# Two attention loops written out, with first scores, class scores and turned maxima in three PSUM banks in turn

## The chip, the cores and the metric

The kernel runs on one core of one Trainium2 chip. The metric is the device time of one execution in microseconds (us), lower is better; a state of the kernel is timed in several executions, and their median is taken. One more execution is profiled.

## The reference

Four images of 512 tokens, 256 features each, pass through: an attention of 16 heads of 16 features without mask ("tok"); a class token put ahead of each image (513 tokens); a causal attention with rotary positions ("rot"); a mixture of experts that takes two of eight experts per token; a causal attention that keeps the 32 largest scores of each row ("top"); and a second mixture of experts. The change touches the first two attentions alone. Cut to these:

```python
logits = einsum('bhqd,bhkd->bhqk', q, k) / sqrt(16)        # tok, 512 x 512 for each head
attn   = softmax(logits)
vals   = einsum('bhqk,bhkd->bhqd', attn, v)
...
h = concatenate([cls_tok, h], axis=1)                      # 513 tokens
scores = einsum('bnqh,bnkh->bnqk', rope(q), rope(k)) / 4   # rot
scores = where(causal, scores, finfo.min)
attn   = softmax(scores); ctx = einsum('bnqk,bnkh->bnqh', attn, v)
```

## The kernel before, in words

The function `attend` computes one attention for four images and four groups of four heads: 16 steps, one for each image and group. Each step computes its scores twice. The **first scores** have queries on the partitions (line 671): a step has 16 units, unit u being tile u // 4 of 128 queries and head u % 4; 512 keys wide in tok, and 128, 256, 384 or 512 wide in rot, with a mask product on top (line 674). VectorE takes each row's maximum of each unit (line 829, negated). Once the 16 maxima of a step are there, GpSimd splits them into two bf16 parts (lines 602 and 604), TensorE turns them with four transposes (`turn_neg`, line 694), ScalarE copies the turned rows out (`neg_copy`, line 798), and SyncE moves them by two DMAs (line 567) to two more rows of the queries. The **second scores** have keys on the partitions (line 705, eight pairs of heads a step, mask at line 708) and so come with the maximum already taken off; ScalarE takes their exponential (line 808), and TensorE multiplies them with the values (line 719, four blocks, V(0) to V(3) a step). ScalarE copies the result out (line 811), TensorE turns it back (`turn_back`, line 727), and VectorE divides by the row sums (`finish`, lines 862 and 865 in tok, 853, 856 and 858 in rot). In rot the class token is the first key: its 16 columns of scores are computed apart (`score_cls`, line 684), and VectorE copies (line 836) and compares them (line 843).

The order on each engine is written by hand. Within step s TensorE works on the second scores and values of s and, between them, on first scores ahead of it: 16 slots of one unit, laid out by `FIRST_PASS` (line 69), with the unit counter starting at `AHEAD` = 8, so that slots 0 to 7 hold units 8 to 15 of step s + 1, and slots 8 to 15 units 0 to 7 of step s + 2. In order a step is: slot 0, second scores (0,0), in rot the class scores, slot 1, (0,1), slot 2, `turn_back`, slot 3, (1,0), slot 4, (1,1), slot 5, V(0), slots 6 and 7, (2,0), slot 8, (2,1), slot 9, V(1), slots 10 and 11, (3,0), slot 12, (3,1), slot 13, V(2), slot 14, V(3), slot 15. `turn_neg` stands ahead of unit 16 + `TURN_AT`: slot 10 in tok, slot 12 in rot. Step 0 has its own layout (`OPENING`, line 71), in which only two units of step 1 are computed ahead of it, and 22 within it.

PSUM has eight banks here: four for the second scores, two for the first scores, which alternate (a unit waits at line 669 for the maximum of the unit two before it), one for the values, and one that class scores and turned maxima share (`ps_cls`, lines 502 and 503). V(0) of step s waits for `finish` of step s - 1 (line 717), since both use the one bank of values; `finish` stands on VectorE behind four maxima of its step (`FINISH_AFTER`).

`over_steps` (line 542) emits eight of the 16 steps: step 0, a hardware loop of three passes over four steps, and three steps at the end. TensorE, ScalarE and VectorE use it; GpSimd and SyncE have all steps written out. A barrier stands at each stage's end (line 99).

## Time and profile before

| | before |
|---|---|
| median of 3 executions | 1893.8 us (1891.9 to 1897.65) |
| the profiled execution | 1901.32 us |
| its span, first to last instruction | 1899.6 us |
| PE (TensorE) busy | 1475.5 us, 78% |
| DVE (VectorE) busy | 1371.4 us, 72% |
| ACT (ScalarE) busy | 829.4 us, 44% |
| POOL (GpSimd) busy | 655.8 us, 35% |
| mean granted TensorE clock | 0.821 of full speed |
| tok attention, first score to last step's copy | 66.5 to 299.4 us |
| rot attention, first class score to last step's copy | 421.0 to 634.5 us |

The profiled execution took 1.7 us more than its span, and 7.5 us more than the median. PE is a matmul on TensorE, PEld its weight load, which overlaps the matmul ahead; a busy share is time in which the profile shows an instruction at work. A matmul's own duration in the records includes its latency, so the distance between the starts of two matmuls that follow at once tells better what one costs. In rows with "x5" the first number is the start and the second the time that all five together took; in square brackets is the idle time of that engine before the row, and whose completion ended it.

### The profile page before, as it was taken

The page shows a single profiled execution, that of the slowest core. Times are in us where ns is not written, and L with a number is a line of the kernel's source. Part 1 is how long each engine was busy: PE and PEld are TensorE (multiplying, and loading weights), DVE is VectorE, ACT ScalarE, POOL GpSimd, SP SyncE. Part 2 cuts the span into 40 slices and gives each one's busy share as a digit, 9 for nine tenths or more (in the row PEclk, how much of TensorE's full clock was granted, in tenths as well). Part 3 has the DMA queues.
Part 4 walks back from the last instruction along what each step waited for, and adds up shares of the span by engine and source line. Part 5 has one row for each costly group of instructions (what it writes and reads, how often), then busy time and mean ns, then how long its engine had stood idle before and what let it go on. Part 6 is the DMA issues. An engine that isn't in the chain of part 4 may idle for free. (4 is left out here: it accounts for less than half of the span.)

```text
span 1899.6 us, 35421 instructions
## 1 busy us (share of the span) xinstructions
PE 1475.5 (78%) x10564; PEld 871.1 (46%) x10565; DVE 1371.4 (72%) x4508; ACT 829.4 (44%) x2060; POOL 655.8 (35%) x1242
## 2 busy tenths in 40 slices
PE   7699998978999859999874776676667667676666
PEld 4133334544444535666552444454455444454454
DVE  5578785555666572111156999999998999999994
ACT  2266665214555422222244444454545554454441
POOL 3300000351221112333301444554555555555550
PEclk9599999988999859999985677767777777767767
DMA  6312115251221520111044012101030012200000
GB/s 167 96 51 63 55 34 181 64 130 41 66 65 39 232 100 27 45 36 44 24 161 128 10 29 65 40 6 30 10 100 11 9 29 51 81 2 12 1 1 13
DMA packets 72649, 111.72 MB, mean 59 GB/s; under 512 B 8940, under 2 KB 58278, under 8 KB 71724
## 3 DMA queue, kind: packets, MB, share of 16 engines
q1 hardware_dynamic: 68748, 101.44, 18.4%
q0 software_dynamic: 3744, 8.42, 1.4%
q8 instruction: 71, 1.16, 0.3%
q14 instruction: 86, 0.70, 0.1%
HBM read 73.86 MB, written 37.52 MB: 59 GB/s over the span
## 5 line engine op out<-in xcount | busy, mean ns | idle before, releaser
L1789 DVE MATCH_REPLACE8 top_left<-top_next,top_left 128x65 f32<-128x65 f32 (+15 forms) x768 | 322.1, 427 | 0.0
L1784 DVE MAX8 top_next<-top_left 128x8 f32<-128x65 f32 (+15 forms) x768 | 300.7, 432 | 0.1
L1223 POOL TENSOR_TENSOR top_e<-top_e,top_left 128x33 f32<-128x33 f32 (+3 forms) x254 | 188.9, 766 | 202.4 <-DVE top_left L1789 202.3
L1510 ACT ACTIVATE top_e<-top_ps_s,top_neg_max 128x129 f32<-128x129 f32 (+15 forms) x256 | 125.6, 491 | 192.4 <-POOL top_neg_max L1688 183.4
L829 DVE TENSOR_REDUCE tok_less<-tok_ps_s 128x1 f32<-128x512 f32 x256 | 163.6, 686 | 50.2 <-PE tok_ps_s L671 49.2
L829 DVE TENSOR_REDUCE rot_less<-rot_ps_s 128x1 f32<-128x128 f32 (+3 forms) x256 | 118.9, 487 | 69.5 <-PE rot_ps_s L674 66.2
L1353 PE MATMUL top_ps_pt<-ident,top_e 128*128 128x128 f32 x640 | 141.0, 349 | 31.6 <-issue 19.7
L2660 DVE TENSOR_TENSOR moe_hid<-moe_act_gate,moe_ps_h 128x512 f32<-128x512 f32 x39 | 26.8, 688 | 164.3 <-ACT moe_act_gate L2621 164.3
L808 ACT ACTIVATE tok_et<-tok_ps_st 128x1024 f32<-128x1024 f32 x128 | 125.9, 1023 | 43.0 <-PE tok_ps_st L705 42.7
L2560 PE MATMUL moe_ps_h<-moe_w,moe_rows_t 128*128 x312 | 143.0, 602 | 0.3 <-DVEq L2489 0.3
L1522 ACT ACTIVATE top_prob_t<-top_ps_pt 128x128 f32<-128x128 f32 (+3 forms) x256 | 104.5, 432 | 73.1 <-PE top_ps_pt L1353 72.6
L1353 PEld LDWEIGHTS top_ps_pt<-ident,top_e 128*128 128x128 f32 x640 | 102.2, 181 | 59.0 <-issue 49.0
L1771 DVE MAX8 top_raw<-top_ps_s 128x8 f32<-128x129 f32 (+15 forms) x256 | 100.7, 433 | 26.9 <-PE top_ps_s L1338 26.7
L808 ACT ACTIVATE rot_et<-rot_ps_st 128x1024 f32<-128x1024 f32 (+3 forms) x128 | 86.2, 698 | 62.0 <-PE rot_ps_st L708 61.8
L1448 PE MATMUL top_ps_x<-gate_x_t,gate_wi 128*128 128x128 f32 (+1 forms) x512 | 93.5, 354 | 22.0 <-ACT top_next_va L1576 8.0
L671 PE MATMUL tok_ps_s<-tok_ks,tok_qs 96*128 96x512 bf16 x256 | 98.2, 415 | 15.3 <-DVEq L890 7.2
L1367 PE MATMUL top_ps_pv<-top_prob_t,top_vs 128*32 128x128 f32 x1280 | 67.0, 355 | 54.5 <-ACT top_prob_t L1522 54.1
L1779 DVE MATCH_REPLACE8 top_left<-top_e 128x129 f32<-128x129 f32 (+15 forms) x256 | 107.5, 427 | 0.1
L1688 POOL TENSOR_SCALAR top_neg_max<-top_raw 128x1 f32<-128x1 f32 x256 | 53.5, 214 | 154.9 <-DVE top_raw L1771 151.0
L1336 PE MATMUL top_ps_s<-top_ks,top_qs 96*32 96x1 bf16 (+7 forms) x1024 | 76.8, 318 | 34.9 <-DMA top_ks<-k_parts 23.7
L1448 PEld LDWEIGHTS top_ps_x<-gate_x_t,gate_wi 128*128 128x128 f32 x512 | 87.4, 266 | 29.7 <-issue 25.8
L2505 POOL DMA_INDIRECT moe_ys<-moe_y,row_to x38 | 38.6, 1016 | 144.9 <-DVE moe_y L2666 144.9
(389 smaller groups left out, 3237.7 us busy)
## 6 DMA issues: line engine op xcount, KB each, us to landing
moe_w<-in_moe_w SPq DMA_DIRECT2D x3, 4096.0 KB, 22.2
last_xs<-zeros SPq DMA_DIRECT2D x1, 5120.0 KB, 21.5
moe_got<-moe_ys SPq DMA_DIRECT2D x8, 512.0 KB, 6.5
top_vs<-v_by_position SPq DMA_DIRECT2D x16, 256.0 KB
k_parts<-rot_parts SPq DMA_DIRECT2D x16, 192.4 KB, 3.2
rot_ks<-k_parts SPq DMA_DIRECT2D x16, 192.4 KB
top_ks<-k_parts SPq DMA_DIRECT2D x16, 192.4 KB
q_parts<-tok_parts SPq DMA_DIRECT2D x16, 192.0 KB, 2.9
```

Of the source, the lines that this page charges most:

```text
L808: act.activation(et[:, kt % 2, 2 * pr:2 * pr + 2, q_from(kt):], ps_st[:, 2 * pr:2 * pr + 2, q_from(kt):], ACT.Exp).then_inc(exp_ok, 1)
L829: dve.tensor_reduce(less[:, g % 2, u:u + 1], ps_s[:, u % 2, 0:keys(qt)], AX_X, ALU.max, negate=True).then_inc(max_ok, 1)
L1223: eng.tensor_tensor(e[:, U % KEPT, 0:w], e[:, U % KEPT, 0:w], left[:, U % 4, 0:w], ALU.subtract).then_inc(prob_ok, 1)
L1353: mm = pe.transpose(ps_t[:, U % 2, ch * P:ch * P + P], e[:, U % KEPT, ch * P:ch * P + P], c.ident[:, :])
L1448: mm = pe.matmul(out[:, i * P:i * P + r], gate_wi[:, ch, f * P:f * P + P], x_t[:, ch, 0:r], start=ch == 0, stop=ch == DC - 1)
L1510: act.activation(e[:, U % KEPT, 0:keys(U)], row(U), ACT.Exp, bias=neg_max[:, U % 4:U % 4 + 1]).then_inc(e_ok, 1)
L1522: act.activation(prob_t[:, m % 2, 0:J + 1, :, QS * (U % 4):QS * (U % 4) + QS], ps_t[:, U % 2, 0:P * (J + 1)].rearrange("p (c h q) -> p c h ...
L1771: dve.max(raw8[:, U % 4, :], row(U)).then_inc(max_ok, 1)
L1779: dve.match_replace(left[:, U % 4, 0:w], e8[:, U % 4, :], e[:, U % KEPT, 0:w], 0.0).then_inc(pick, 1)
L1784: dve.max(next8[:, U % 2, step // 2, :], left[:, U % 4, 0:keys(U)]).then_inc(pick, 1)
L1789: ins = dve.match_replace(left[:, U % 4, 0:w], next8[:, U % 2, step // 2 - 1, :], left[:, U % 4, 0:w], 0.0)
L2560: mm = pe.matmul(ps_h[:, k % 2, half, :], rows_t[:, k % 2, ch, :], w1[:, ch, bass.ds(e, 1), half * S:half * S + S].rearrange("p a n -> p ( ...
```

## The change

The three compute engines' loops over steps are written out, all 16 steps. The two banks of first scores and the shared bank of class scores and turned maxima become one ring of three: every unit, every block of class scores and every block of turned maxima takes the next bank, after a wait for the reader of what stood there three users before (the maximum, the copy of the class scores, or the copy of the turned maxima). In rot the counter starts at 10 rather than 8: slots 0 to 5 hold units 10 to 15 of step s + 1 and slots 6 to 15 units 0 to 9 of step s + 2, and `turn_neg`, still ahead of unit 20, comes to stand at slot 10. VectorE copies the class scores right behind the maximum of slot 0 rather than ahead of that of unit 15. Ahead of step 0, after `turn_neg(0, 0)`, the units of step 1 from 2 up to `ahead` are computed, and step 0 is laid out as all others. Waits that counted from 2 (`max_ok`) count from 0.

```diff
-OPENING = ((2, 1, 2), (1, 2, 1, 1), (2, 1, 1, 2), (1, 1, 2, 1))
-AHEAD = 8
+SCORE_BANKS = 3
+AHEAD = {False: 8, True: 10}
 BEGUN = 2
 TURN_AT = {False: 2, True: 4}
...
+    ahead = AHEAD[causal]
     turn_at = units + TURN_AT[causal]
...
-        ps_s = c.psum(st, f"{tag}_ps_s", [P, 2, S])
+        ps_s = c.psum(st, f"{tag}_ps_s", [P, SCORE_BANKS, S])
         ps_pv = c.psum(st, f"{tag}_ps_pv", [P, S])
-        ps_cls = c.psum(st, f"{tag}_ps_cls", [P, S])
-        neg_t = ps_cls[:, :].bitcast(BF16)[0:NEG_PARTS * HG, S:]
...
-        def over_steps(eng, step):
-            step(0, 0, False, True, True)
-            with eng.Fori(0, B - 1) as b:
-                for g in range(1, G + 1):
-                    step(b, g, True, True, True)
-            for g in range(1, G):
-                step(B - 1, g, True, g + 1 < G, g + 2 < G)
+        def over_steps(step):
+            for n in range(steps):
+                step(n // G, n % G, n > 0, n + 1 < steps, n + 2 < steps)
+
+        bank_of, users = {}, []
+
+        def take_bank(pe, use, n):
+            if len(users) >= SCORE_BANKS:
+                used, count = users[-SCORE_BANKS]
+                pe.wait_ge({"unit": max_ok, "cls": cls_out, "neg": nt_out}[used], count)
+            bank_of[use, n] = len(users) % SCORE_BANKS
+            users.append((use, n + 1))
+            return ps_s[:, bank_of[use, n], :]
+
+        def neg_bank(n):
+            return ps_s[:, bank_of["neg", n], :].bitcast(BF16)[0:NEG_PARTS * HG, 0:S]
...
-                    pe.wait_ge(max_ok, b * (G * units) + (g * units + u + 1))
+                    out = take_bank(pe, "unit", (b * G + g) * units + u)
...
 (score_cls)
+                out = take_bank(pe, "cls", b * G + g)
...
 (turn_neg)
                 pe.wait_ge(neg_ok, b * G + (g + 2))
-                if not (isinstance(b, int) and b == 0 and g == 0):
-                    pe.wait_ge(nt_out, b * G + g)
+                take_bank(pe, "neg", b * G + g)
...
 (step of TensorE)
-                first = isinstance(b, int) and b == 0 and g == 0
-                counts = OPENING if first else plan
-                at = [BEGUN if first else AHEAD]
+                at = [ahead]
...
             turn_neg(0, 0)
-            over_steps(pe, step)
+            score_units(0, 1, range(BEGUN, ahead))
+            over_steps(step)
...
 (step of VectorE)
-                begun = BEGUN if first else AHEAD
                 if more:
-                    maxima(b, g + 1, range(begun, begun + FINISH_AFTER))
+                    maxima(b, g + 1, range(ahead, ahead + plan[0][0]))
+                    if causal:
+                        cls_maxima(b, g + 1)
+                    maxima(b, g + 1, range(ahead + plan[0][0], ahead + FINISH_AFTER))
                 if before:
                     finish(b, g - 1)
                 if more:
-                    maxima(b, g + 1, range(begun + FINISH_AFTER, units - 1))
-                    if causal:
-                        cls_maxima(b, g + 1)
-                    maxima(b, g + 1, range(units - 1, units))
+                    maxima(b, g + 1, range(ahead + FINISH_AFTER, units))
                 if more2:
                     maxima(b, g + 2, (0,))
                 if more and causal:
                     take_lower(b, g + 1)
                 if more2:
-                    maxima(b, g + 2, range(1, AHEAD))
+                    maxima(b, g + 2, range(1, ahead))
...
-            maxima(0, 1, range(1, BEGUN))
-            over_steps(dve, step)
+            maxima(0, 1, range(1, ahead))
+            over_steps(step)
```


## Rows read from the trace of the kernel before

**Rows 1.** busy us of PE, PEld, DVE, ACT, POOL by stretch; granted clock, DMA share, GB/s

```profile
150.00:200.00 50.00, 47.65 (x277) 15.75 (x271) 39.92 (x67) 33.62 (x39) 4.12 (x12) 1.00 0.20 58
...
500.00:550.00 50.00, 45.75 (x489) 24.60 (x487) 32.94 (x85) 26.53 (x45) 10.62 (x28) 1.00 0.27 64
```

**Rows 2.** waits, first attention, 120 to 280 us: total, times, longest

```profile
PEld tok_ps_s L671 <- DVE tok_less L829: 66.5, 132, 0.8
```

**Rows 3.** waits, causal attention, 460 to 610 us

```profile
PEld rot_ps_s L671 <- DVE rot_less L829: 30.8, 61, 0.8
...
PE rot_ps_st L705 <- DMA rot_qs<-rot_neg_rows: 9.2, 12, 0.8
```

**Rows 4.** timeline of ScalarE: start, us, line, operation, idle before and its releaser

```profile
105.36 0.60 ACT L811 ACTIVATE tok_pv_rows<-tok_ps_pv 128x512 f32<-128x512 f32 x1 [1.74 <-PE tok_ps_pv L719]
...
158.32 0.60 ACT L811 ACTIVATE tok_pv_rows<-tok_ps_pv 128x512 f32<-128x512 f32 x1 [1.54 <-PE tok_ps_pv L719]
...
171.52 0.60 ACT L811 ACTIVATE tok_pv_rows<-tok_ps_pv 128x512 f32<-128x512 f32 x1 [1.54 <-PE tok_ps_pv L719]
...
277.51 0.60 ACT L811 ACTIVATE tok_pv_rows<-tok_ps_pv 128x512 f32<-128x512 f32 x1 [1.52 <-PE tok_ps_pv L719]
...
452.46 0.60 ACT L811 ACTIVATE rot_pv_rows<-rot_ps_pv 128x512 f32<-128x512 f32 x1 [0.56 <-PE rot_ps_pv L719]
...
613.57 0.60 ACT L811 ACTIVATE rot_pv_rows<-rot_ps_pv 128x512 f32<-128x512 f32 x1 [0.79 <-PE rot_ps_pv L719]
```

**Rows 5.** timeline of one step of the first attention, TensorE and VectorE

```profile
185.01 3.17 DVE L829 TENSOR_REDUCE tok_less<-tok_ps_s 128x1 f32<-128x512 f32 x5 [0.62 <-PE tok_ps_s L671]
...
188.49 0.42 DVE L865 TENSOR_TENSOR ctx<-tok_ps_pv,tok_rden 128x256 f32 x1
...
189.06 1.07 PE L719 MATMUL tok_ps_pv<-tok_et,tok_vs 128*32 128x512 f32 x8 [0.30 <-ACT tok_et L808]
...
190.06 0.60 PE L671 MATMUL tok_ps_s<-tok_ks,tok_qs 96*128 96x512 bf16 x2
...
190.50 0.60 PE L705 MATMUL tok_ps_st<-tok_qs,tok_ks 98*128 98x512 bf16 x2
...
191.23 0.39 PE L671 MATMUL tok_ps_s<-tok_ks,tok_qs 96*128 96x512 bf16 x1
```

**Rows 6.** timeline of one step of the causal attention

```profile
537.43 0.59 ACT L798 ACTIVATE rot_neg_rows<-rot_ps_cls 8x512 bf16<-8x512 bf16 x1 [1.49 <-PE rot_ps_cls L694]
...
540.51 0.39 PE L705 MATMUL rot_ps_st<-rot_qs,rot_ks 98*128 98x512 bf16 x1 [0.76 <-DMA rot_qs<-rot_neg_rows]
...
544.30 0.42 DVE L858 TENSOR_TENSOR rot_raw<-rot_ps_pv,rot_cls_part 128x256 f32<-128x256 f32 x1
...
544.87 1.07 PE L719 MATMUL rot_ps_pv<-rot_et,rot_vs 128*32 128x512 f32 x8
...
547.10 0.23 PE L671 MATMUL rot_ps_s<-rot_ks,rot_qs 96*128 96x128 bf16 x1 [0.17 <-DVE rot_less L829]
...
548.78 0.23 PE L671 MATMUL rot_ps_s<-rot_ks,rot_qs 96*128 96x128 bf16 x1
...
549.35 0.39 PE L694 MATMUL rot_ps_cls<-ident_bf,rot_neg 128*8 128x128 bf16 x4
```

**Rows 7.** timeline of the two openings, first second-scores of step 0

```profile
83.84 1.03 PE L705 MATMUL tok_ps_st<-tok_qs,tok_ks 98*128 98x512 bf16 x2 [3.42 <-DMA tok_qs<-tok_neg_rows]
...
435.98 0.61 PE L705 MATMUL rot_ps_st<-rot_qs,rot_ks 98*128 98x512 bf16 x1 [2.58 <-DMA rot_qs<-rot_neg_rows]
```

**Rows 8.** busy time by stretch of the two openings, columns as in rows 1

```profile
100.00:102.00 2.00, 2.00 (x11) 0.89 (x11) 1.93 (x4) 0.91 (x2) 0.00 (x0) 0.76 0.00 0
...
444.00:446.00 2.00, 2.00 (x12) 0.39 (x4) 0.19 (x1) 0.00 (x0) 0.00 (x0) 0.57 0.00 0
...
421.80:431.40 9.60, 7.79 (x35) 2.36 (x32) 7.43 (x18) 0.00 (x0) 3.57 (x5) 0.50 0.27 73
```

**Rows 9.** instruction transfers, 450 to 500 us: queue, packets, MB, share

```profile
q8 instruction: 4, 0.07, 0.6%
```

More of the change, by code:

```diff
@@ L592, in negate @@
             def negate(s):
-                pool.wait_ge(max_ok, 2 + units * (s + 1))
+                pool.wait_ge(max_ok, units * (s + 1))
                 low = less[:, s % 2, :]
@@ L748, in scores @@
                         at[0] += 1
-                scores(counts[0][0])
+                scores(plan[0][0])
                 second(b, g, 0, 0)
@@ L753, in step @@
                     score_cls(b, g + 1)
-                scores(counts[0][1])
+                scores(plan[0][1])
                 second(b, g, 0, 1)
-                scores(counts[0][2])
+                scores(plan[0][2])
                 if before:
                     turn_back(b, g - 1)
-                for kt, (n0, n1, n2, n3) in enumerate(counts[1:]):
+                for kt, (n0, n1, n2, n3) in enumerate(plan[1:]):
                     scores(n0)
@@ L767, in step @@
                 values(b, g, NQ - 1)
-                scores(units + AHEAD - at[0])
+                scores(units + ahead - at[0])
             if causal:
@@ L788, in cls_exp @@
                 act.wait_ge(sc_ok, b * G + (g + 1))
-                if not (isinstance(b, int) and b == 0 and g < 2):
+                if not (b == 0 and g < 2):
                     act.wait_ge(fin_ok, b * G + g)
@@ L795, in neg_copy @@
                 act.wait_ge(nt_mm, b * G + (g + 1))
[L796 removed]
+                if not (b == 0 and g == 0):
                     act.wait_ge(neg_in, b * (G * STEP_NEGS) + g * STEP_NEGS)
[L798 removed]
+                act.activation(neg_rows[:, :], neg_bank(b * G + g), ACT.Copy).then_inc(nt_out, 1)
             def step(b, g, before, more, more2):
@@ L818, in _ @@
                 cls_exp(0, 0)
-            over_steps(act, step)
+            over_steps(step)
         @block.vector
@@ L825, in maxima @@
                     qt = u // HG
-                    if u == 0 and not (isinstance(b, int) and b == 0 and g == 0):
+                    if u == 0 and not (b == 0 and g == 0):
                         dve.wait_ge(neg_ok, b * G + g)
                     dve.wait_ge(s_mm, b * (G * units) + (g * units + u + 1))
-                    dve.tensor_reduce(less[:, g % 2, u:u + 1], ps_s[:, u % 2, 0:keys(qt)], AX_X, ALU.max, negate=True
+                    bank = bank_of["unit", (b * G + g) * units + u]
+                    dve.tensor_reduce(less[:, g % 2, u:u + 1], ps_s[:, bank, 0:keys(qt)], AX_X, ALU.max, negate=True
                                       ).then_inc(max_ok, 1)
@@ L833, in cls_maxima @@
                 dve.wait_ge(cls_mm, b * G + (g + 1))
-                if not (isinstance(b, int) and b == 0 and g < 2):
+                if not (b == 0 and g < 2):
                     dve.wait_ge(sc_ok, b * G + (g - 1))
-                dve.tensor_scalar(cls_less[:, g % 2, :], ps_cls[:, 0:units], -1.0, None, ALU.mult).then_inc(cls_out, 1)
+                dve.tensor_scalar(cls_less[:, g % 2, :], ps_s[:, bank_of["cls", b * G + g], 0:units], -1.0, None, ALU.mult).then_inc(cls_out, 1)
             def take_lower(b, g):
-                dve.wait_ge(max_ok, b * (G * units) + (g * units + units + 2))
+                dve.wait_ge(max_ok, b * (G * units) + (g * units + units))
                 dve.wait_ge(cls_out, b * G + (g + 1))
```

16 lines of the change are left out of this document (7 added, 9 removed).

## The prediction

> **What bounds the kernel now.** Read the busy times by stretch first [rows 1]. Each attention stage ends in a barrier, so what it gains reaches the end of the kernel; the stretches from 150 and from 500 us show what limits it. TensorE is busy 47.65 and 45.75 of 50 us, VectorE only 39.92 and 32.94. But a record of TensorE includes latency, so "busy" isn't yet "full". The waits tell more: in tok the weight loads of first scores waited 66.5 us for maxima, 132 times in about twelve steps [rows 2]; in rot they waited 30.8 us, and the second scores 9.2 us for the DMA that brings the turned maxima, once in each of twelve steps [rows 3]. A weight load that waits costs only what is left after the matmul ahead of it, so the sizes must come from the timeline. Last, ScalarE's copy of the values at the end of each step gives the period [rows 4]: tok (277.51 - 105.36) / 13 = 13.24 us, rot (613.57 - 452.46) / 13 = 12.39 us. The first step of each is an opening of its own, on a TensorE at 1.2 GHz.
>
> **Tok, steady steps.** On TensorE two first scores take 0.44 us up to the next second score (190.06 to 190.50), 0.22 each; a pair of second scores then takes 0.43 us and would end at 190.93, but the next unit starts at 191.23 [rows 5]. That is 0.30 us of waiting for a bank. It happens three times a step in the same form: before slots 1, 8 and 12. The third bank removes all three. The one at slot 1 is not a gain, though: V(0) waits for `finish`, and `finish` is VectorE's. VectorE runs five maxima from 185.01 in 3.17 us (0.634 each), then `finish`, which ends at 188.49 + 0.42 = 188.91; V(0) starts at 189.06 [rows 5]. Its five maxima begin after the score behind V(3), at a point that no bank moves, since VectorE was idle 0.62 us before it. So V(0) keeps its place, and of 0.90 us the step gets 0.60. Next limits: slot 12 stands three places behind the turned maxima in the ring and now waits for ScalarE's copy of them. That copy starts 0.2 us after the transposes and takes 0.59 us; TensorE has two units and a pair of second scores to do meanwhile, 0.44 + 0.43 = 0.87 us, which just covers it. V(3) follows its exponentials within 0.1 us. I take 0.58 us a step, bounds 0 (the copy's wait comes in full) and 0.90 (V(0) earlier too), and 13 x 0.58 = 7.5 us.
>
> **Rot, steady steps.** Here the step closes on a chain, not on an engine: turned maxima, copy, DMA, second scores (0,0) of the next step. The copy starts at 537.43 and the second score at 540.51, 3.08 us later, 0.76 us of it TensorE idle [rows 6]. Now `turn_neg` moves from slot 12 to slot 10. In the new step, from second score (0,0) as zero:
> - to V(0): before 544.87 - 540.51 = 4.36. `finish` now stands behind two maxima of 384 and two of 512 keys instead of four of 384, and behind the class copy of 0.17: up to 0.43 us later. It ended at 544.30 + 0.42 = 544.72 and V(0) followed at once, so it counts; part lies in VectorE's idle time around the DMA wait. I take 4.56 (bounds 4.36 and 4.79).
> - V(0) to the end of V(1), where 548.78 starts: before 3.91. Two bank waits go: 0.33 ahead of 547.10 (the mask product before it started at 546.71 and streams 0.06) and one like it of 0.21 ahead of the next unit. Slots 6 and 7 shrink from 512 to 128 keys, 0.27 to 0.125 us each. 3.91 - 0.54 - 0.29 = 3.08.
> - the four transposes: 0.32. The maxima they need are ready: unit 15 is now at slot 5, ahead of V(0), where it was at slot 7.
> - to the copy 0.19, and the chain's 3.08: 3.27.
> Sum 4.56 + 3.08 + 0.32 + 3.27 = 11.23 us. What TensorE has to do behind the transposes (ten blocks: five pairs of slots and scores, V(2), V(3), each at its width) comes to about 3.0 us, and slot 12 waits some 0.2 for the copy, so engine and chain meet at the same time. Of 12.39 I take off 1.18 us a step, 13 x 1.18 = 15.3 us; bounds 0.6 (only the earlier turn pays) and 1.7 (TensorE's sum of 10.6 us alone). The last two steps have fewer units and wait for the same chain: 0.7 us together.
>
> **The openings.** Second scores began at 83.84 and 435.98, after 3.42 and 2.58 us of idle TensorE behind the DMA [rows 7]. Six units of step 1 in tok (0.65 us each on VectorE, 4 us) go into that wait, and eight, mostly narrow, in rot. Step 0 took 105.36 - 83.84 = 21.5 and 452.46 - 435.98 = 16.5 us. The granted clock was at its lower level, 0.50, until within the stretches 100 to 102 and 444 to 446; their means, 0.76 and 0.57, put the rise at 101.0 and 445.7 [rows 8], 17.2 and 9.7 us into the steps. At 2.4 GHz the work of these would be 17.2 / 2 + 4.3 = 12.9 and 9.7 / 2 + 6.8 = 11.65 us. Tok loses six units of 0.22: 11.6; rot loses units 4 to 10 and gains two, net 0.9: 10.75. With x us at the lower level the time is that plus x / 2. In tok TensorE had idle pieces up to the rise and now has none, as in rot; I take the nearer row's x = 9.7 for both: 16.4 (saves 5.1) and 15.6 (saves 0.9). Bounds: x = 17.2 and x = 5 in tok, 1.3 and 7.4 us saved; 0 and 3 in rot. Ahead of them, in the first 16 maxima of rot, VectorE was busy 7.43 of 9.60 us [rows 8]: three banks let it run through, at most 2.2 us; the loads of the later steps still drain in the DMA queue then, so I take 1.5. In tok the same could give 0.9; there the loads drain until shortly before 83.84, so I take 0.
>
> **Writing out.** The steps on either side of a loop return are like the others: 158.32 to 171.52 is 13.20 us [rows 4]. So the returns cost nothing to remove. The Trainium skill ("Runtime: NRT & Kernel Launch", Instruction fetch mechanics) says that a taken branch breaks the sequential prefetch and can force a fetch before execution goes on. By that rule two returns in each stage, each at the price of the nearest small transfer (3.08 us), would give 12 us more, 1851 us; the trace disagrees, and the sum leaves it out. What writing out adds is code to fetch: in the first pass of the rot loop four packets of 16 KB came for TensorE in 50 us [rows 9], at periods equal to the later passes', in which none came. I price it at 0, with the bound below. Register arithmetic of the loops' waits goes; it isn't seen in a wait, 0.
>
> **Sum.** 7.5 + 15.3 + 0.7 + 5.1 + 0.9 + 1.5 = 31.0 us off. The profiled execution would go from 1901.3 to 1870.3; it lay 7.5 us above the median of the runs shown, so the median goes from 1893.8 to 1863. Later stages start that much earlier and keep their length; the top attention's VectorE chain isn't touched.
>
> **Rivals.**
> 1. The shared ring gives the steady gain back. A slot held by turned maxima or class scores is free only when ScalarE or VectorE, busy with other things, has copied it; then the ring works as two banks for a stretch of each step. For it: slot 12 has only about 0.1 us of cover in tok and none in rot. Against: one such stretch in 18 users. Tok's steady gain is then 0 and rot's 0.6 a step: 13 x 0.6 + 5.1 + 0.9 + 1.5 = 15.3 off, 1878.5 us. Chance 0.14.
> 2. The written-out code can't be fetched in time (the other side). With eight more steps in each stage, some 17 more 16 KB packets for TensorE alone; if each stalls it for as long as the small DMA's 3.08 us, 52 us are added and 31 taken off: 1915 us. It decides from 1.8 us a packet. Against it stand the four packets of [rows 9], which cost nothing. Chance 0.05, and 0.01 for other losses.
> 3. VectorE sets both loops: with TensorE ahead, `finish` comes late against V(0) by as much as the banks gave, and the turn's place doesn't matter because the landing is late anyway; the openings' gain is eaten by the clock. Against: VectorE's own sums, 10.8 and 8.3 us, lie well under both periods. Within 0.3% of before, about 1892 us. Chance 0.05.
>
> **How the numbers follow.** The forecast, 1863, has 0.75, its own range 1852 to 1874 (the bounds of steady rot, 7 us each way, are the widest term, the openings 4). The range reaches up into rival 1: 1851 to 1880. Under 0.3%, 5.7 us, a difference can't be told from none here. Faster: 0.75 + 0.14 = 0.89; same 0.05; slower 0.06.
>
> **What would show it.** Periods of ScalarE's copy of the values: 12.66 in tok, 11.2 in rot. The waits of first scores for maxima mostly gone in both, but V(0) in tok still starting right behind `finish`. In rot the transposes directly behind V(1), and the wait for the turned rows' DMA shorter, 0.1 us or less a step. Clock up at about 93.5 us in tok. Step 0 of 16.4 and 15.6 us. The forecast is wrong if the third unit behind the transposes waits for ScalarE's copy by more than 0.3 us, if TensorE's weight loads wait for "issue" in both loops where instruction packets arrive, or if tok's period stays at 13.2.

## The result and the profile after

| | before | after |
|---|---|---|
| median | 1892.85 us (1891.33 to 1897.65, 4 runs) | 1849.61 us (1844.89 to 1853.71, 4 runs) |
| ratio | | 0.9768, 95% interval 0.9748 to 0.9789 |
| profiled execution, span | 1901.32, 1899.6 us | 1851.23, 1849.4 us |
| mean granted clock | 0.821 | 0.821 |

The kernel became faster by 43.2 us. The forecast was 1863, 31 us less; its range began at 1851, so the result lies 1.4 us outside of it, on the fast side. In a second series, again beside runs of the kernel before, the changed kernel took 1850.43 us against 1896.53, a ratio of 0.9751 (0.9733 to 0.9770).

The span splits as follows (us, all from the timelines; "pre-step" is from the first score to second score (0,0) of step 0, "step 0" from there to ScalarE's first copy of the values, the period is the mean of 13 steps, "last two" is the rest up to the sixteenth copy):

| profiled runs | tok: pre-step | step 0 | period | last two | rot: pre-step | step 0 | period | last two | all behind rot |
|---|---|---|---|---|---|---|---|---|---|
| before | 17.36 | 21.52 | 13.242 | 21.93 | 14.98 | 16.48 | 12.393 | 20.97 | 1265.1 |
| after | 17.32 | 15.61 | 12.472 | 21.55 | 12.90 | 12.46 | 10.969 | 18.40 | 1258.1 |

What the two attentions gave is 232.96 - 216.61 = 16.4 us in tok and 213.54 - 186.36 = 27.2 us in rot, 43.5 together; the stages behind them were 6.9 us shorter. The rest (the stretches ahead of tok and between the two, 0.3 us) makes up the 50.2 us between the spans. That the medians lie only 43.2 apart is because the profiled execution of before lay 8.5 us above its median, and that of after 1.6: the two profiled executions are 50.1 apart, and 50.1 - 8.5 + 1.6 = 43.2.

The busy times of the changed kernel in one steady stretch of each stage answer to [rows 1]; the columns are the same:

```profile
150.00:200.00 50.00, 48.70 (x291) 16.84 (x289) 42.22 (x73) 35.86 (x41) 4.11 (x12) 1.00 0.23 64
480.00:530.00 50.00, 48.98 (x559) 28.92 (x556) 37.30 (x97) 29.92 (x51) 11.66 (x33) 1.00 0.29 69
```

TensorE did 291 matmul records instead of 277 in the same 50 us, and 559 instead of 489. In rot it is now busy 48.98 of 50 us, where it was 45.75. VectorE does more per microsecond too and is still not full.

The waits of first scores, from 115 to 264 us in tok (total, times, longest), against [rows 2]:

```profile
PEld tok_ps_s L679 <- DVE tok_less L838: 30.2, 36, 0.8
...
PE tok_ps_pv L728 <- DVE ctx L874: 3.9, 12, 0.3
PEld tok_ps_s L679 <- ACT tok_neg_rows L806: 2.4, 12, 0.2
```

36 waits in twelve steps are left of 132, three a step, and these three are weight loads that stand behind a block of values of 1.07 us, where the wait costs nothing. The second line is a matmul that truly waits: V(0) for `finish`, 0.3 us in each of the twelve steps. The third is the new wait of the shared ring, for ScalarE's copy of the turned maxima: it is there, once a step, and 0.2 us long. The same in rot, 440 to 570 us, against [rows 3]:

```profile
PEld rot_ps_s L679 <- DVE rot_less L838: 4.9, 12, 0.4
...
PEld rot_ps_s L679 <- ACT rot_neg_rows L806: 1.9, 11, 0.2
```

The wait for the DMA of the turned rows, 9.2 us before, has no row in the steady steps any more. The periods come from ScalarE's copies of the values (steps 0, 13 and 15 of each stage), as in [rows 4]:

```profile
99.00 0.60 ACT L819 ACTIVATE tok_pv_rows<-tok_ps_pv 128x512 f32<-128x512 f32 x1 [1.22 <-PE tok_ps_pv L728]
...
261.13 0.60 ACT L819 ACTIVATE tok_pv_rows<-tok_ps_pv 128x512 f32<-128x512 f32 x1 [1.22 <-PE tok_ps_pv L728]
...
282.68 0.60 ACT L819 ACTIVATE tok_pv_rows<-tok_ps_pv 128x512 f32<-128x512 f32 x1 [1.19 <-PE tok_ps_pv L728]
...
430.27 0.60 ACT L819 ACTIVATE rot_pv_rows<-rot_ps_pv 128x512 f32<-128x512 f32 x1 [1.07 <-PE rot_ps_pv L728]
...
572.87 0.60 ACT L819 ACTIVATE rot_pv_rows<-rot_ps_pv 128x512 f32<-128x512 f32 x1 [1.07 <-PE rot_ps_pv L728]
...
591.27 0.60 ACT L819 ACTIVATE rot_pv_rows<-rot_ps_pv 128x512 f32<-128x512 f32 x1 [0.55 <-PE rot_ps_pv L728]
```

(261.13 - 99.00) / 13 = 12.47 and (572.87 - 430.27) / 13 = 10.97 us. One step of tok, the same place as in [rows 5]; a row with a number in brackets waited that long ahead of it:

```profile
148.75 0.60 PE L679 MATMUL tok_ps_s<-tok_ks,tok_qs 96*128 96x512 bf16 x2
...
149.18 3.08 DVE L838 TENSOR_REDUCE tok_less<-tok_ps_s 128x1 f32<-128x512 f32 x5 [0.63 <-PE tok_ps_s L679]
...
152.46 0.42 DVE L874 TENSOR_TENSOR ctx<-tok_ps_pv,tok_rden 128x256 f32<-128x256 f32 x1
...
153.03 1.07 PE L728 MATMUL tok_ps_pv<-tok_et,tok_vs 128*32 128x512 f32 x8 [0.32 <-DVE ctx L874]
...
157.17 0.59 ACT L806 ACTIVATE tok_neg_rows<-tok_ps_s 8x512 bf16<-8x512 bf16 x1
...
157.81 0.10 PEld L679 LDWEIGHTS tok_ps_s<-tok_ks,tok_qs 96*128 96x128 bf16 x1 [0.20 <-ACT tok_neg_rows L806]
```

V(0) starts 153.03 - 149.18 = 3.85 us behind the start of the five maxima; before it was 189.06 - 185.01 = 4.05. It still waits for `finish`, with TensorE idle for 0.32 us ahead of it, about as before (0.30). The unit that follows the turned maxima in the ring comes at 157.81, once the copy that started at 157.17 is through. And one step of rot, against [rows 6]:

```profile
496.42 0.39 PE L714 MATMUL rot_ps_st<-rot_qs,rot_ks 98*128 98x512 bf16 x1
...
500.45 0.42 DVE L867 TENSOR_TENSOR rot_raw<-rot_ps_pv,rot_cls_part 128x256 f32<-128x256 f32 x1
...
501.02 1.07 PE L728 MATMUL rot_ps_pv<-rot_et,rot_vs 128*32 128x512 f32 x8 [0.25 <-DVE rot_raw L867]
...
503.94 0.39 PE L703 MATMUL rot_ps_s<-ident_bf,rot_neg 128*8 128x128 bf16 x4
...
504.36 0.59 ACT L806 ACTIVATE rot_neg_rows<-rot_ps_s 8x512 bf16<-8x512 bf16 x1 [0.41 <-PE rot_ps_s L703]
...
505.00 0.10 PEld L679 LDWEIGHTS rot_ps_s<-rot_ks,rot_qs 96*128 96x128 bf16 x1 [0.17 <-ACT rot_neg_rows L806]
...
507.40 0.39 PE L714 MATMUL rot_ps_st<-rot_qs,rot_ks 98*128 98x512 bf16 x1
```

The second score at 507.40, 3.04 us behind the start of the copy, has no wait in brackets: its rows are there when TensorE comes to it. Where 0.76 us of TensorE lay idle there before, V(0) now waits 0.25 us for `finish`. A smaller wait is that of the ring: the unit at 505.00 waits 0.17 us for the copy of the turned maxima, and here, unlike in tok, no matmul covers it (the one before it, a mask product, started 0.22 us earlier; elsewhere in the step the next matmul follows such a product at 0.06 us).

### The profile page after: what moved, and what is told of

Its sections match the earlier page's. It is cut to its first block and busy times, and to the rows that moved or that the text cites. A ratio compares the mean times of both kernels' runs of the same rounds, so it can differ in the third digit from the quotient of the medians.

```text
span 1849.4 us, 34139 instructions
## 1 busy us (share of the span) xinstructions
PE 1455.2 (79%) x10564; PEld 873.9 (47%) x10565; DVE 1368.8 (74%) x4508; ACT 827.3 (45%) x2060; POOL 653.9 (35%) x1242
## 5 line engine op out<-in xcount | busy, mean ns | idle before, releaser
L1359 PE MATMUL top_ps_pt<-ident,top_e 128*128 128x128 f32 x640 | 140.8, 349 | 28.7 <-issue 17.2
L1454 PE MATMUL top_ps_x<-gate_x_t,gate_wi 128*128 128x128 f32 (+1 forms) x512 | 97.4, 364 | 22.0 <-ACT top_next_va L1582 8.0
L1454 PEld LDWEIGHTS top_ps_x<-gate_x_t,gate_wi 128*128 128x128 f32 x512 | 91.1, 276 | 29.8 <-issue 25.9
```

What stands on the lines that cost most here:

```text
L1359: mm = pe.transpose(ps_t[:, U % 2, ch * P:ch * P + P], e[:, U % KEPT, ch * P:ch * P + P], c.ident[:, :])
L1454: mm = pe.matmul(out[:, i * P:i * P + r], gate_wi[:, ch, f * P:f * P + P], x_t[:, ch, 0:r], start=ch == 0, stop=ch == DC - 1)
```

## The experiments

The experiments ran in three series, each beside runs of the kernel before. What they showed, in the form of the table above (us; the period is the mean of all 13 steps behind step 0, the first of them included):

| | median | tok: pre-step | step 0 | period | last two | rot: pre-step | step 0 | period | last two | behind rot |
|---|---|---|---|---|---|---|---|---|---|---|
| e1, written out alone | 1891.38 | 17.76 | 18.51 | 13.256 | 21.65 | 14.94 | 15.41 | 12.303 | 21.05 | 1264.6 |
| e2, written out, and the ring | 1866.26 | 17.84 | 14.92 | 12.469 | 21.55 | 13.22 | 13.40 | 11.742 | 20.95 | 1260.8 |
| e3, written out, and the causal order | 1880.70 | 17.54 | 18.37 | 13.255 | 21.65 | 14.95 | 15.35 | 11.455 | 18.54 | 1264.4 |
| e4, written out, and the new opening | 1884.96 | 17.48 | 13.95 | 13.258 | 21.65 | 15.01 | 13.70 | 12.288 | 20.22 | 1263.5 |
| after, again | 1850.43 | 17.58 | 13.99 | 12.468 | 21.55 | 13.54 | 13.35 | 10.968 | 18.41 | 1258.9 |
| e5, ring and order | 1856.17 | 17.73 | 15.44 | 12.468 | 21.55 | 12.54 | 13.80 | 11.045 | 18.40 | 1258.9 |
| e6, `finish` at 3 | 1839.07 | 17.23 | 14.20 | 12.073 | 21.16 | 12.87 | 12.05 | 10.646 | 18.08 | 1258.6 |
| e7, kept busy | 1849.60 | 17.97 | 13.55 | 12.468 | 21.55 | 13.28 | 13.55 | 10.972 | 18.41 | 1256.7 |
| e8, `finish` at 2 | 1847.54 | 17.88 | 13.48 | 12.268 | 21.35 | 13.62 | 13.27 | 10.980 | 18.42 | 1255.5 |
| e9, two banks, at 3 | 1898.10 | 17.08 | 18.78 | 13.428 | 21.82 | 14.95 | 16.48 | 12.388 | 21.12 | 1261.0 |
| before, again | 1894.06 | 17.67 | 17.99 | 13.242 | 21.94 | 14.98 | 16.48 | 12.395 | 20.92 | 1262.2 |

The kernel before had medians of 1895.40, 1896.53 and 1894.60 us in the three series (e1 to e4; after again, e5 to e7; e8, e9 and before again).

**e1: the loops written out, nothing else.** Two banks, one shared bank, the old order and the old openings stay. The switches, against the changed kernel (cut; `RING` off gives the shared bank back, `CLS_LATE` the late copy of the class scores):

```diff
-SCORE_BANKS = 3
-AHEAD = {False: 8, True: 10}
+OPENING = ((2, 1, 2), (1, 2, 1, 1), (2, 1, 1, 2), (1, 1, 2, 1))
+RING = False
+SCORE_BANKS = 3 if RING else 2
+AHEAD = {False: 8, True: 8}
+OLD_OPENING = {False: True, True: True}
+CLS_LATE = True
```

> The kernel before with nothing changed but that the 16 steps of both attentions are written out on the three compute engines; two banks of first scores, shared bank, old order and opening. My theory: in the hardware loop VectorE's address of the output of finish was worked out from the loop's register between reciprocal and product, 0.15 us of gap against 0.03 in the steps that stand outside the loop; 12 steps of tok gain 0.11 us each, so tok's period goes from 13.24 to 13.13, rot's stays at 12.39, the kernel at about 1891.5 (-1.4). Rival A (loop returns cost a fetch): two returns a stage at about 3 us, 12 us less, 1881. Rival B (code fetch stalls written-out code): slower than before, with TensorE waiting for issue wherever instruction packets land.

Measured: 1891.38 us against 1895.40, ratio 0.9978 (0.9968 to 0.9987). The periods are 13.256 and 12.303 where they were 13.242 and 12.393. There is no stall on code, and nothing to gain at the returns: in before, the steps across a return are among the shorter ones (13.20 us in tok and 12.33 in rot, where others of the same pass take 13.29 and 12.45). But the written-out steps of rot, 12.27 to 12.31 us from the second on, are 0.09 us shorter on average than those of the loop, 1.2 us in 13 steps. That is spread over the pass; its cause was not looked for. Step 0 of tok, 18.51 us, doesn't show a gain against the second profile of the kernel before (below; 17.99). The rest of the 4 us is not located. One thing did change in a step of tok, VectorE's and TensorE's rows:

```profile
169.50 3.18 DVE L857 TENSOR_REDUCE tok_less<-tok_ps_s 128x1 f32<-128x512 f32 x5 [0.62 <-PE tok_ps_s L698]
...
172.59 0.25 DVE L890 RECIPROCAL tok_rden<-tok_ps_pv 128x16 f32<-128x16 f32 x1
172.87 0.42 DVE L893 TENSOR_TENSOR ctx<-tok_ps_pv,tok_rden 128x256 f32<-128x256 f32 x1
...
173.44 1.07 PE L747 MATMUL tok_ps_pv<-tok_et,tok_vs 128*32 128x512 f32 x8 [0.20 <-DVE ctx L893]
```

The product at 172.87 starts 0.28 us after the reciprocal; before, in the loop, it was 188.49 - 188.10 = 0.39. Its output address came from the loop's register there and is a constant here. So V(0) comes 3.94 us behind the start of the maxima instead of 4.05, and yet the period stays, where 13.13 was expected. The likely reason is that with two banks the units behind V(0) wait for their maxima anyway, so that the wait only moves there; e9 (below) shows such a move.

**e2: the ring of three banks, old order and openings.** As e1, with `SCORE_BANKS = 3`, every user taking the next bank, and the class scores copied behind slot 0's maximum as in the changed kernel.

> The changed kernel with the old openings and the old causal counter (8 ahead, turned maxima at slot 12); so written out plus the ring of three banks. My theory: tok period 12.47 as in the changed kernel; in rot the bank waits of 0.54 us a step go, but the chain from the turned maxima over the DMA still closes the step: 4.36 + 3.94 + 0.50 + 3.08 = 11.88 us. Together -10.0 - 6.6 and 1 to 2 us in the last steps: 1874 to 1876. Rival (the ring alone would do it, the moved turn is idle): rot period 11.0 and about 1865. Rival (the ring is held up by ScalarE's copy): rot period 12.2 or more.

Measured: 1866.26 us, ratio 0.9847 (0.9831 to 0.9864). All of tok's steady gain is here (12.469), and 0.56 us a step in rot. Rot's wait for the DMA of the turned rows, 440 to 570 us:

```profile
PE rot_ps_st L733 <- DMA rot_qs<-rot_neg_rows: 7.6, 11, 0.7
```

With the ring alone TensorE still stands 0.7 us a step before the turned rows: the banks shorten the way up to the turn, and the chain behind it still closes the step. The time was 8 to 10 us below what was expected (1874 to 1876); the periods account for 2 of them (rot 11.742 for 11.88), step 0 of the two stages and what lies behind rot for the rest.

**e3: the causal order alone.** As e1, with `AHEAD = {False: 8, True: 10}` and the class copy behind slot 0's maximum.

> The kernel before, written out, with the new causal order alone (10 units ahead, turned maxima at slot 10, class copy early) on two banks and the shared bank, old openings. My theory: rot period 4.56 + 3.46 + 0.42 + 3.08 = 11.5, with TensorE and the chain meeting; tok 13.13. 13 x 0.87 = 11.3, 1.4 for the writing out and 2 in the last steps: 1878. Rival (banks and order are one effect, neither works alone): rot 12.2 to 12.4, 1890.

Measured: 1880.70 us, ratio 0.9916 (0.9899 to 0.9932), 2.7 more than expected. The period from its copies is (596.41 - 447.50) / 13 = 11.455:

```profile
447.50 0.60 ACT L838 ACTIVATE rot_pv_rows<-rot_ps_pv 128x512 f32<-128x512 f32 x1 [0.56 <-PE rot_ps_pv L747]
...
596.41 0.60 ACT L838 ACTIVATE rot_pv_rows<-rot_ps_pv 128x512 f32<-128x512 f32 x1 [1.07 <-PE rot_ps_pv L747]
```

The first of these 13 steps took 12.35 us and the other twelve 11.38 each, so the order takes 0.91 us off a steady step (12.29 in e1), the ring 0.56 (11.73 in e2), and both together 1.32 (10.97): they nearly add. What they remove differs, though. With the order alone TensorE no longer waits for the DMA of the turned rows in any of these twelve steps. The copy and the second score of one of them:

```profile
502.54 0.59 ACT L825 ACTIVATE rot_neg_rows<-rot_ps_cls 8x512 bf16<-8x512 bf16 x1 [0.51 <-PE rot_ps_cls L722]
...
505.83 0.38 PE L733 MATMUL rot_ps_st<-rot_qs,rot_ks 98*128 98x512 bf16 x1
```

The second score comes 3.29 us behind the copy, without a wait. So the order alone takes the step off the chain of copy and DMA and leaves it to TensorE and its waits for banks (the same distance is 3.04 us in the changed kernel), and the ring then shortens those.

**e4: the new openings alone.** As e1, with all units up to 8 of step 1 ahead of step 0 and its own layout gone.

> The kernel before, written out, with the new openings alone (units of step 1 up to 8 computed in the wait for the first DMA, step 0 laid out as the others) on two banks, old causal order. My theory: the openings' gain is work taken out of step 0 and an earlier rise of the clock: step 0 of tok from 21.5 to about 16, of rot from 16.5 to 13 to 15.5; 1882 to 1885. Rival (the clock rises as late as before since two banks leave TensorE idle pieces): tok 20, rot 15.5, 1889.

Measured: 1884.96 us, ratio 0.9935 (0.9911 to 0.9959), as expected. Step 0 took 13.95 us in tok, where about 16 was expected, and 13.70 in rot; e1 and e3 with the old opening have 18.5 and 15.4. One more difference lies at the other end, in the last step of rot, first in e1, then in e4 (columns as in [rows 1]):

```profile
620.56:630.34 9.78, 8.38 (x68) 4.17 (x68) 0.85 (x3) 5.99 (x11) 1.24 (x2) 0.83 0.01 3
```

```profile
612.53:621.49 8.96, 7.09 (x68) 3.23 (x68) 0.85 (x3) 5.89 (x10) 1.24 (x2) 1.00 0.01 3
```

The same 68 matmuls took 0.82 us less where the granted clock stayed at 1.00. In e1 it was at its lower level for some 3.3 us of this step (9.78 x 0.17 / 0.5). Before it TensorE had waited 1.39 us for the DMA of the turned rows, but it had done so in e4 too.

**After, again.** The same kernel as after.

> The changed kernel once more, for the spread of its openings: my theory is that the moment at which the clock rises in step 0 differs by several us from one execution to the next with the same code, while periods repeat to 0.01 us. So periods 12.47 and 10.97, step 0 of tok anywhere from 14 to 17 us. Rival (the opening's length is fixed by the code): 15.6 and 12.5 again within 0.3 us. Time 1846 to 1852.

The periods repeat to 0.004 us, and step 0 does not: 13.99 instead of 15.61 in tok, 13.35 instead of 12.46 in rot.

**e5: ring and order with the old openings.** As the changed kernel, with `OPENING` and `BEGUN` for step 0.

> The changed kernel with the old openings alone (two units of step 1 ahead, 22 units within step 0). My theory: ring and order give the periods, 12.47 and 10.97; the new openings are worth the six units taken out of tok's step 0, 1.3 to 2.6 us by the clock, and 1 to 2 us in rot: 1852 to 1854. Rival (the new openings bring the clock up early, as I had put it in the prediction): 5 to 6 us in tok, 1857.

Measured: 1856.17 us, ratio 0.9792 (0.9773 to 0.9810), 5.7 us above after again and nearer to the rival (1857) than to the theory. Its profile doesn't bear out the rival's reason, though. Step 0 is 1.9 us longer in all (15.44 against 13.99, 13.80 against 13.35), and the stretch ahead of it 1.0 us shorter in rot (12.54 against 13.54). The mean period of 11.045 in rot is an effect of the old opening as well: the first step behind step 0 took 11.93 us, the other twelve 10.96 to 10.99 as in the changed kernel. Together that is 2 us in the two attentions. The profiled execution was the fastest of its four, 2.8 us below their median, so the rest of the 5.7 is not located. With the ring in place step 0 of tok is shorter with the old opening too (14.92 in e2 and 15.44 here, against 18.5 in e1), so the new opening is worth less there than in e4; a likely reason is that the old one then waits less for banks, which was not tried by itself.

**e6: `finish` behind three maxima.**

```diff
-FINISH_AFTER = 4
+FINISH_AFTER = {False: 3, True: 3}
```

> The changed kernel with finish behind three maxima of its step instead of four, in both attentions. My theory: V(0) in both loops still waits for finish (tok 0.40 us past the point at which TensorE is ready, rot 0.3); one maximum less ahead of it removes that wait: periods 12.07 and 10.67, 13 x 0.7 = 9 us less, 1840. Rival (the wait moves into the next wait for a bank, as in the loop before): periods unchanged within 0.1, 1849.

Measured: 1839.07 us (1838.17 to 1841.76), ratio 0.9702 (0.9686 to 0.9719), 11.4 us faster than the changed kernel on the same chip and the fastest kernel of this study. The periods fall to 12.073 and 10.646. In tok's step V(0) no longer waits:

```profile
173.34 0.42 DVE L893 TENSOR_TENSOR ctx<-tok_ps_pv,tok_rden 128x256 f32<-128x256 f32 x1
...
174.12 1.07 PE L747 MATMUL tok_ps_pv<-tok_et,tok_vs 128*32 128x512 f32 x8
```

`finish` ends at 173.34 + 0.42 = 173.76 and V(0) starts 0.36 us later, right behind the score ahead of it. That confirms what the waits of after name as the next limit.

**e7: TensorE kept busy in the openings.** Dummy products beside each first score ahead of step 0, to bring the clock up earlier.

```diff
+                    if warm[0]:
+                        pe.matmul(ps_st[:, 3, 0:warm[0]], c.ident_bf[0:PARTS * HD, :], k[0:PARTS * HD, h, k0:k0 + warm[0]],
+                                  start=True, stop=True)
```

> The changed kernel with one product more, whose result nobody reads, behind each first score of the two openings (256 columns in tok, 128 in rot), in time that TensorE spends waiting for VectorE. My theory: TensorE without idle pieces there comes to 2.4 GHz before step 0 begins, unless the wait for the DMA (about 2 us) lets it fall; if it stays, step 0 of tok takes 11.6 us instead of 15.6 and rot's 11 instead of 12.5, 1844; if it falls, nothing. Rival (the dummy products delay the first scores): openings 1 us longer, 1851.

Measured: 1849.60 us, ratio 0.9756 (0.9739 to 0.9773), the same as after again. The stretches in which its clock changed (columns as in [rows 1]):

```profile
72.00:74.00 2.00, 1.89 (x10) 0.67 (x8) 2.00 (x4) 0.00 (x0) 1.93 (x2) 0.92 0.78 133
82.00:84.00 2.00, 0.00 (x0) 0.00 (x0) 1.03 (x2) 0.00 (x0) 0.00 (x0) 0.65 0.11 43
...
88.00:90.00 2.00, 2.00 (x10) 0.66 (x12) 1.44 (x3) 1.25 (x3) 0.00 (x0) 0.65 0.00 0
```

The granted clock went up to 1.00 at about 72.3 us, was back at 0.50 at about 82.6, while TensorE did nothing (the second stretch) and waited for the DMA of the turned rows, and rose again at about 89.4. TensorE had run its last matmul before that wait at 81.29. The early rise brought nothing ahead of the wait, as step 0 began 17.97 us behind the first score (17.58 in after again), and it was lost when step 0 began.

**e8: `finish` behind two maxima.** As e6, with `FINISH_AFTER = 2`.

> The changed kernel with `finish` behind two maxima of a step instead of four. With three, V(0) of tok started at 174.12, 0.36 us behind the end of `finish` (173.34 + 0.42), so `finish` no longer decides there, and TensorE's weight loads show no wait but the short ones for maxima. If TensorE is the bound of tok from there on, a still earlier `finish` gives nothing: period 12.07, time 1839 +- 2. Rival: the maxima behind `finish` come later by one more, TensorE finds its bank taken at slot 3, and the step grows by up to 0.4 us: 12.5 and 11.0, time 1849. Second rival: each maximum taken from ahead of `finish` gives another 0.35 us a step: 1830.

Measured: 1847.54 us, ratio 0.9758 (0.9730 to 0.9787); periods 12.268 and 10.980, 0.20 and 0.33 worse than with three. That 12.07 and 1839 would stay was wrong; the first rival was right in kind. A step of tok:

```profile
172.51 0.60 PE L755 MATMUL tok_ps_pv<-ident,tok_pv_rows 128*128 128x128 f32 x4
...
173.15 0.26 DVE L890 RECIPROCAL tok_rden<-tok_ps_pv 128x16 f32<-128x16 f32 x1
...
173.44 0.42 DVE L893 TENSOR_TENSOR ctx<-tok_ps_pv,tok_rden 128x256 f32<-128x256 f32 x1
...
173.78 2.47 DVE L857 TENSOR_REDUCE tok_less<-tok_ps_s 128x1 f32<-128x512 f32 x4
...
174.52 0.10 PEld L698 LDWEIGHTS tok_ps_s<-tok_ks,tok_qs 96*128 96x128 bf16 x1 [0.51 <-DVE tok_less L857]
...
174.84 1.07 PE L747 MATMUL tok_ps_pv<-tok_et,tok_vs 128*32 128x512 f32 x8
```

The reciprocal can't start before TensorE's `turn_back` is done (172.51 + 0.60 = 173.11), so it gets no earlier than with three; but one maximum more stands behind it, and the unit ahead of V(0) waits for its bank. V(0) starts 0.98 us after the end of `finish` (173.44 + 0.42 = 173.86).

**e9: two banks, `finish` behind three.** As e1, with `FINISH_AFTER = 3`.

> The kernel before, its loops written out, with `finish` behind three maxima instead of four, everything else as before (two banks in turn for first scores, one shared bank, old order, old openings). Told apart: whether the early `finish` needs the third bank. If V(0) is an extra term, the period falls by about the 0.4 us that it gave beside the ring: 12.87 in tok, time 1891 - 26 x 0.36 = 1882. If the two banks' pace takes the wait over, as it did when V(0) came 0.08 us earlier in the loops written out alone, the period stays at 13.2 and the time at 1890.

Measured: 1898.10 us, ratio 1.0018 (1.0004 to 1.0031): the same edit that gives 11 us beside the ring costs something without it. Periods 13.428 and 12.388, against e1's 13.256 and 12.303. The step of tok:

```profile
170.79 0.42 DVE L893 TENSOR_TENSOR ctx<-tok_ps_pv,tok_rden 128x256 f32<-128x256 f32 x1
...
171.13 1.88 DVE L857 TENSOR_REDUCE tok_less<-tok_ps_s 128x1 f32<-128x512 f32 x3
...
171.86 0.10 PEld L698 LDWEIGHTS tok_ps_s<-tok_ks,tok_qs 96*128 96x128 bf16 x1 [0.76 <-DVE tok_less L857]
171.87 0.39 PE L698 MATMUL tok_ps_s<-tok_ks,tok_qs 96*128 96x512 bf16 x1 [0.26 <-DVE tok_less L857]
...
172.19 1.06 PE L747 MATMUL tok_ps_pv<-tok_et,tok_vs 128*32 128x512 f32 x8
```

`finish` is done at 171.21, V(0) starts only at 172.19: the unit ahead of it stands in TensorE's queue and waits for the maximum of the unit two before, which `finish` now delays. Neither of the two expectations had the sign right; the second named the place.

**Before, again.** The kernel before, profiled once more.

> The kernel before, profiled a second time, to see how far its openings and the stage behind the causal attention vary. If the moment at which TensorE's clock rises in step 0 of tok varies by run, step 0 comes out at 15 to 20 us instead of 21.5 and the rise less than 17.2 us into it; periods stay at 13.24 and 12.39 within 0.02. If that late rise belongs to the kernel before, step 0 is 21.5 again.

Its periods are the old ones, its step 0 of tok is 17.99 us instead of 21.52. The busy times of the stretch in which the clock rose there (columns as in [rows 1], the granted clock is the third from the end), and below them the same for after and for after again:

```profile
90.00:92.00 2.00, 1.43 (x11) 0.22 (x4) 1.07 (x3) 0.12 (x1) 0.00 (x0) 0.98 0.00 0
```

```profile
92.00:94.00 2.00, 2.00 (x14) 0.63 (x13) 1.81 (x4) 1.19 (x2) 0.42 (x2) 0.88 0.00 0
...
422.00:424.00 2.00, 2.00 (x12) 1.10 (x10) 1.37 (x3) 0.85 (x2) 0.00 (x0) 0.60 0.00 0
```

```profile
88.00:90.00 2.00, 2.00 (x12) 0.37 (x11) 0.83 (x2) 1.13 (x2) 0.00 (x0) 0.85 0.00 0
```

A mean of 0.98 between levels 0.50 and 1.00 puts the rise of before, again at 90.1, 7.7 us into its step 0 (which began at 82.4); the profile of before had it at 101.0, 17.2 us in [rows 8]. In after it is 92.5, 9.1 us in, and in after again 88.6, 5.6 us in. Ahead of the rise TensorE was busy 1.64 to 2.00 us of each 2 us in both profiles of the kernel before, and 2.00 of 2 in both of the changed one.

## Why the prediction missed, step by step

The waits that were to go did go in both loops, but four steps of the working failed. The stages behind rot don't "keep their length": their change was put at nothing without a reason, and they took 6.9 us less (5 in the means of all profiles, below). V(0) in tok doesn't "keep its place". The pieces of rot's chain were sized 0.25 us a step too long. And step 0 and the last two steps were undersized, the latter without a working. Nearly all misses lie to one side, and the range was narrower than the text's own bounds.

| term, us off | forecast | profiled | miss |
|---|---|---|---|
| tok, 13 steady steps | 7.5 | 10.0 | 2.5 |
| rot, 13 steady steps | 15.3 | 18.5 | 3.2 |
| last two steps, both | 0.7 | 3.0 | 2.3 |
| step 0 of tok | 5.1 | 5.9 | 0.8 |
| step 0 of rot | 0.9 | 4.0 | 3.1 |
| ahead of step 0, tok | 0 | 0.0 | 0 |
| ahead of step 0, rot | 1.5 | 2.1 | 0.6 |
| sum | 31.0 | 43.5 | 12.5 |
| stages behind rot | 0 | 6.9 | 6.9 |

**Tok, steady.** The bank waits went about as worked out: from V(0) to the start of the next five maxima the step took 13.24 - 4.05 = 9.19 us and now takes 12.47 - 3.85 = 8.62, 0.57 less for the forecast 0.60. The step "V(0) keeps its place" failed by 0.20 us a step, 2.6 us in all. Two things move it: the five maxima take 3.08 instead of 3.17 us where three banks feed them (3.18 in e1 with two), and the product of `finish` follows the reciprocal 0.11 us sooner (e1 shows that this belongs to the writing out). No row of before shows the first; the second is shown there by the steps outside the loop, where the reciprocal starts at 267.64 and the product at 267.92, 0.28 later. The copy's wait came as 0.2 us a step and cost nothing that can be seen: the matmuls on either side of it (157.51 and 157.95) follow each other at the usual 0.44 us.

**Rot, steady.** Second score (0,0) to V(0): forecast 4.56, measured 501.02 - 496.42 = 4.60. V(0) to the transposes: forecast 3.08, measured 503.94 - 501.02 = 2.92; the working took the distance from V(1) to the next score (0.78 us before) for that from V(1) to the transposes, which is shorter (503.94 - 503.27 = 0.67). Transposes to copy: forecast 0.51 (0.32 and 0.19), measured 0.42. Copy to the next second score: forecast 3.08 for the chain, measured 3.04 without a wait, so engine and chain meet there as forecast, and which of them sets the step was not separated. Sum 10.98, against 11.23: the miss of 0.25 us a step is the last three pieces. e2 bears out that the ring alone leaves the DMA's wait, 0.7 us a step. e3 shows that the order alone removes it, and that the bank waits are then the longer way.

**The last two steps** were put at 0.7 us without a working of their own; 0.4 came in tok and 2.6 in rot. The last but one of rot fell from 11.23 to 9.44 us, and that belongs to the order: it is 11.27 in e1, 11.17 in e2 and 9.59 in e3, 1.7 us off for e3, more than the 0.91 of a steady step. The last one fell from 9.74 to 8.96, and that goes with the clock: it took 9.7 to 9.8 us in the five profiles in which the granted clock fell to 0.50 in it (before, before again, e1, e2, e9) and 8.95 to 8.97 in the eight in which it stayed at 1.00. The five have both the old opening and the old order, the eight at least one of the new ones (e4 only the opening), and why the clock stayed up there was not tried. So some 0.8 us of this term is the clock's.

**Step 0.** The forecast took x, the time from the step's start to the rise of the clock, from one profile as if it belonged to the code. In rot x was 9.7 us there and 5.8 in after (the mean of 0.60 in the stretch from 422 puts the rise at 423.6, and the step began at 417.81). That alone gives 10.75 + 5.8 / 2 = 13.7; 12.46 was measured, so 1.2 us more went than the formula has, and their cause stays open. In tok the formula gives 11.6 + 9.1 / 2 = 16.2 for after (measured 15.6) and 11.6 + 5.6 / 2 = 14.4 for after again (14.0), but 17.2 / 2 + 4.3 + 7.7 / 2 = 16.8 for before, again, which took 18.0; a likely reason, not shown by itself, is that with two banks the step at full speed has waits of its own, which a late rise had hidden. In tok before's profile was the odd one: four other profiles with the old opening and two banks (e1, e3, e9, before again) have 18.0 to 18.8 us. Against their mean of 18.4, the four profiles of the new opening beside the ring (after, after again, e6, e8; 13.5 to 15.6, mean 14.3) gain 4.1, where 5.1 had been forecast against the odd one. Most of that 4.1 comes with the ring and not with the opening: e2 and e5, ring with old opening, have 14.9 and 15.4.

**The stages behind rot** "keep their length", said the sum. In seven profiles without both ring and order (before, before again, e1, e2, e3, e4, e9) they take 1263.1 us on average, 1260.8 to 1265.1; in six with both (after, after again, e5, e6, e7, e8) 1257.8, 1255.5 to 1258.9. The ranges don't overlap, so this is a difference of some 5 us, in code that the change doesn't touch; with 5 us in the sum the forecast would have been 1858. The first stage behind rot, from the last copy to its last transposed block, took 65.4 to 66.7 us in the seven and 62.9 to 64.7 in the six, 2.9 us of the 5 on average; the other 2 were not followed. Where the longer and the shorter one part, the granted clock differs: the same 6 us of the stage, 30 us behind the last copy of rot, in before and in after again:

```profile
664.50:670.50 6.00, 6.00 (x22) 5.19 (x23) 3.52 (x17) 1.80 (x6) 0.69 (x4) 0.50 0.90 365
```

```profile
619.70:625.70 6.00, 5.24 (x37) 4.28 (x36) 4.90 (x24) 2.38 (x9) 1.05 (x5) 1.00 0.93 384
```

TensorE did 37 matmul records at 1.00 where it did 22 at 0.50. In these 6 us the clock was 1.00 in five of the six; in after and in before again it was 0.72, and they are the slowest of the six (64.7) and the fastest of the seven (65.4). So the first stage's length goes with the clock granted in it, and the sum's zero was wrong there. What decides on the clock there stays open (below), and so does whether the ring and the order cause it.

**The rivals.** Rival 1 (the ring gives the gain back) is not what happened: its wait exists, 0.2 us a step, in both stages. In tok it is covered, and in rot it leaves TensorE idle for some 0.16 us (505.00); neither comes near the steady gain. Rival 2 (code can't be fetched) fell with e1: eight more written-out steps in each stage, no period longer by more than 0.014 us. By the Trainium skill ("Runtime: NRT & Kernel Launch", Instruction fetch mechanics) the two loop returns in each stage could have cost something, 12 us by the prediction's price; the trace of before has its shorter steps across them, and e1 without them has 13.256 us in tok and 0.09 us a step less in rot, so the measurement speaks against a price at the returns, as the sum had it. Rival 3 (VectorE sets both loops) is half alive: `finish` is what V(0) waits for in both stages, 0.32 and 0.25 us, and e6 shows that it was worth 11 us.

**The range.** The text's own bounds were 13 x 0.32 = 4.2 us more in tok, 13 x 0.52 = 6.8 more in rot, 2.3 and 2.1 in step 0 of the two, 0.7 and 0.9 ahead of them: 17 us below 1863, or 1846. The range stopped at 1851. Some unknowns were taken at the careful end (0 ahead of tok, of a possible 0.9) and others in the middle or at the nearer row (V(0) in rot, the clock's rise); why nearly all came out on one side is not shown. With the low end at 1846 the result would have been inside, in part by luck: the stages behind rot and the last two steps, 9.2 us of the misses, had no bound at all.

## What to carry to other kernels

When a wait is taken away, read in the trace which wait ends last next, and size it: here V(0)'s wait for `finish`, worth 11 us for one constant, and worth less than nothing as long as two banks set the pace (e6 against e9). Where several edits shorten one chain, work out each piece of the chain between named rows, the last steps and the openings as well, and add up the bounds before the range is cut. Look at each step by itself before a mean period is compared: a first step that differs moved two of them here by 0.08 us. Don't take the moment at which TensorE's clock rises from a single profile: with the same code step 0 differed by 3.5 us with it. And don't put untouched stages at zero without looking at how far they vary between profiles.

## What the runs showed of the hardware

- The granted clock of TensorE rose 17.2 us into step 0 of tok in one profile of the kernel before and 7.7 us in another, 9.1 and 5.6 us in two of the kernel after, with the same code in each pair. In e7 it rose at 72.3 us and fell again at 82.6, within a wait of TensorE for a DMA. In the last step of rot it fell to 0.50 for some 3 us in e1 and not in e4, with the same matmuls and the same wait of 1.39 us ahead of them; the step took 9.78 and 8.96 us.
- In tok the VectorE product whose output address came from the loop's register started 0.39 us after the reciprocal ahead of it, with a constant address 0.28 us.
- Five maxima of 512 columns take 3.17 to 3.18 us with two banks and 3.08 with three.
- The stages that the change doesn't touch took 5 us less behind the denser kernel, 2.9 of them in the first of these stages, in which the clock that TensorE was granted stayed up for longer. Why it did was not tried: in e3 and e4 it was at 1.00 at the end of rot as well, and the next stage took 66.2 us all the same.
